# Orders of work written out item by item outside the loop, a wider tile of row maxima, and other orders inside the loop

## The diff under test

Outside the loop every engine now has a list of its own, in which each item names its pair (`k:b.1/f2` is the keys of batch b of pair 1, in duo2) and, on TensorE, its place in PSUM. There is one list for what runs ahead of the loop and one for what follows it. The set-up of the weights (load_*, set_*, split_*, scale_*, ffn*, ones, wout_t) consists of items of these lists too. Semaphore counts and the reader of a PSUM place are found from the whole written run. The load of the down weights moves from ScalarE's queue to SyncE's and has a semaphore of its own, and both gate and up loads are now issued by ScalarE. The copy of the transposed output weights moves from VectorE to ScalarE. The tile of row maxima is widened from 8 to 128 columns per block, is set to zero once, and is transposed whole. The orders in the loop are others, and the loop covers steps 12 to 31.

```diff
 BODY = 4
-SETUP_AT = (1, 15)
-SCALE_WEIGHTS_AT = (2, 0)
-FIRST_FULL = 5
-
-
+FIRST_FULL = 6
...
 PE_ORDER = orders("""
-    av:1a@4/w0 mt:a@3/n6 av:0b@4/w2 k:b@2/f0 s:3a@3/w3 s:2a@3/w1 mx:1b@2/w32 k:a@2/h0 av:0a@4/w1 g:a@3/h2
-    s:1a@3/w3 s:3b@3/w1 s:1b@3/w0 mx:0a@2/w32 s:0b@3/w1 av:1b@4/w0 g:b@2/h1 mx:0b@2/w32 down@6/n1 s:2b@3/w3
-    xt@5/n5 s:0a@3/w0 mx:1a@2/w13 mt:b@2/n4 gu:1@5/n5 yt@4/n1 gu:0@5/w1
+    gu:0@6/w1 av:1a@4/w3 mt:b@3/n1 yt@5/n0 av:0b@4/w2 mt:a@3/n6 k:b@2/f0 s:3a@3/w3 s:2a@3/w1 mx:1b@2/w32 k:a@2/h0
+    av:0a@4/w1 g:a@3/h2 s:1a@3/w3 s:3b@3/w1 s:1b@3/w0 mx:0a@2/w32 s:0b@3/w1 av:1b@4/w0 g:b@2/f1 mx:0b@2/w23
+    xt@5/n0 down@6/n1 s:0a@3/w2 s:2b@3/w1 gu:1@5/n0 mx:1a@2/w23
 """)
 ACT_ORDER = orders("""
-    exp:3b@4 exp:1b@4 exp:0b@4 p_hi:0b@4 p_hi:1b@4 p_hi:1a@4 g_hi:b@3 xn2@6 exp:2b@4 xt_hi@6 exp:0a@4 p_hi:3b@4
-    tanh:1@6 max_row:b@3 c_hi@1 p_hi:0a@4 h_hi:1@6 tanh:0@6 xn@1 max_row:a@3 x_hi@1 p_hi:2b@4 h_hi:0@6 k_hi:b@2
-    exp:3a@3 exp:2a@3 p_hi:3a@3 k_hi:a@2 p_hi:2a@3 g_hi:a@3 exp:1a@3
+    g_hi:a@4 exp:1a@4 exp:3b@4 exp:1b@4 c_hi@2 xn@2 exp:0b@4 xn2@6 p_hi:1b@4 g_hi:b@3 xt_hi@6 p_hi:0b@4 x_hi@2
+    exp:0a@4 exp:2b@4 tanh:1@6 p_hi:1a@4 p_hi:2b@4 p_hi:0a@4 h_hi:1@6 tanh:0@6 p_hi:3b@4 max_row:b@3 max_row:a@3
+    h_hi:0@6 k_hi:b@2 exp:3a@3 exp:2a@3 p_hi:3a@3 k_hi:a@2 p_hi:2a@3
 """)
 DVE_ORDER = orders("""
-    norm:0a@5 k_lo:a@3 g_lo:a@4 max:1a@3 max:0a@3 nmr2@6 rsum:1b@5 norm:1b@5 stats@0 max:0b@3 max:1b@3 finish@7
-    g_lo:b@3 xt_lo@6 nmr@1 max:2a@3 x2@5 gate:1@6 up:1@6 max:3a@3 stats2@5 h_lo:1@6 gate:0@6 rsum:1a@4 mean@0
-    norm:1a@4 up:0@6 rsum:0b@4 norm:0b@4 mean2@5 h_lo:0@6 eps2@5 eps@0 k_lo:b@2 max:3b@2 max:2b@2 rsum:0a@4
+    max:0b@3 g_lo:b@3 xt_lo@6 eps@1 max:1b@3 stats@0 finish@7 gate:1@6 max:3a@3 up:1@6 max:2a@3 h_lo:1@6 gate:0@6
+    rsum:1a@4 norm:1a@4 x2@5 up:0@6 rsum:0b@4 stats2@5 norm:0b@4 h_lo:0@6 k_lo:b@2 nmr@1 mean2@5 max:3b@2 max:2b@2
+    rsum:0a@4 eps2@5 norm:0a@4 k_lo:a@2 g_lo:a@3 max:1a@2 nmr2@5 max:0a@2 rsum:1b@4 norm:1b@4 mean@0
 """)
 POOL_ORDER = orders("""
-    c_lo@2 p_lo:2a@4 rstd@1 p_lo:0b@4 sum:0b@5 sum:1b@5 sum:2b@5 x_lo@2 p_lo:1b@4 p_lo:3b@4 p_lo:1a@4 p_lo:0a@4
-    p_lo:2b@4 rstd2@5 p_lo:3a@3 sum:0a@4 sum:1a@4 sum:2a@4
+    p_lo:3b@4 p_lo:3a@3 rstd2@5 p_lo:2a@3 sum:0a@4 sum:1a@4 c_lo@1 sum:0b@4 p_lo:1b@3 sum:2a@4 x_lo@1 sum:1b@4
+    p_lo:0b@3 sum:2b@4 p_lo:1a@3 rstd@0 p_lo:0a@3 p_lo:2b@3
 """)
 SP_ORDER = orders("""
-    load_c@1 move_hi:a@4 move_lo:a@4 move@3 move_hi:b@3 load_pair@4 move_lo:b@3 load_x@0 store@7
-""")
-
+    move_hi:b@3 load_x@0 move_lo:a@3 load_pair@5 move_lo:b@3 store@7 load_c@1 move@2 move_hi:a@2
+""")
+
+PE_BEFORE = script("""
+    set_a.0/n6 set_t.0/n2 set_b.0/n2 k:b.0/f3 k:a.0/f0 mx:1b.0/w12 mx:0a.0/w21 mx:0b.0/w03 ffn:3.0/n0 mt:b.0/n1
+    g:b.0/f1 mx:1a.0/w32 ffn:0.0/w0 mt:a.0/n6 k:b.1/f2 s:3a.0/w3 s:2a.0/w1 k:a.1/f0 mx:1b.1/w32 s:3b.0/w1 g:a.0/f2
+    s:1a.0/w1 s:1b.0/w3 s:0b.0/w0 mx:0a.1/w12 s:0a.0/w3 mx:0b.1/w20 g:b.1/h1 s:2b.0/w3 ffn:4.0/n0 mt:b.1/n1
...
+ACT_BEFORE = script("""
+    load_gu.0 xn.0 xn.1 x_hi.0 c_hi.0 x_hi.1 wout_t.0 c_hi.1 ones:0.0 ones:1.0 k_hi:b.0 k_hi:a.0 c_hi.2 xn.2
+    ffn_hi:3.0 max_row:b.0 g_hi:b.0 x_hi.2 ffn_hi:0.0 max_row:a.0 c_hi.3 k_hi:b.1 exp:3a.0 exp:2a.0 k_hi:a.1
...
+DVE_BEFORE = script("""
+    ones:3.0 ones:2.0 stats.0 mean.0 stats.1 eps.0 mean.1 eps.1 nmr.0 nmr.1 split_a.0 scale_gu.0 stats.2 mean.2
+    eps.2 split_b.0 nmr.2 k_lo:b.0 max:3b.0 max:2b.0 k_lo:a.0 max:1a.0 max:0b.0 max:1b.0 max:0a.0 ffn_lo:3.0
+    max:2a.0 max:3a.0 g_lo:b.0 ffn_lo:0.0 k_lo:b.1 stats.3 mean.3 max:3b.1 eps.3 k_lo:a.1 max:2b.1 nmr.3 g_lo:a.0
...
+POOL_BEFORE = script("""
+    rstd.0 rstd.1 c_lo.0 x_lo.0 x_lo.1 c_lo.1 rstd.2 c_lo.2 rstd.3 p_lo:2a.0 p_lo:3a.0 p_lo:1b.0 x_lo.2 p_lo:0b.0
...
+SP_BEFORE = script("""
+    load_qk.0 load_x.0 load_x.1 load_vo.0 load_c.0 load_pair.0 load_x.2 load_x.3 load_c.1 move.0 load_c.2 move.1
+    move_lo:b.0 move_hi:a.0 load_x.4 load_c.3 load_down.0 move_hi:b.0 move_lo:a.0 move_hi:a.1 move_lo:b.1
+    move_hi:b.1 move.2 move_lo:a.1 load_x.5 load_c.4 move_hi:a.2 move_hi:b.2 move_lo:a.2 load_pair.1 move.3
...
+PE_AFTER = script("""
...
+    g:a.30/f2 s:1a.30/w3 s:3b.30/w1 s:1b.30/w0 mx:0a.31/w23 s:0b.30/w1 av:1b.29/w0 mx:0b.31/w23 g:b.31/h1 xt.28/n0
+    down.27/n1 s:0a.30/w2 s:2b.30/w3 yt.29/n1 gu:1.28/n0 mt:b.31/n1 mx:1a.31/w23 gu:0.28/w1 mt:a.31/n5 av:1a.30/w3
+    s:3a.31/w2 s:2a.31/w3 av:0b.30/w2 av:0a.30/w0 av:1b.30/w3 g:a.31/f2 s:3b.31/w0 s:1b.31/w3 s:1a.31/w1 xt.29/n5
+    down.28/n1 s:0b.31/w3 gu:1.29/n4 yt.30/n0 s:0a.31/w3 s:2b.31/w1 av:1a.31/w0 gu:0.29/w3 av:0b.31/w0 av:0a.31/w2
+    av:1b.31/w1 xt.30/n1 down.29/n7 gu:1.30/n6 yt.31/n3 gu:0.30/w1 xt.31/n5 gu:1.31/n7 gu:0.31/w0 down.30/n6
+    down.31/n2
+""")
...
-        nmax = sb("nmax", [P, 2, IT, H], F16)
+
+        nmax = sb("nmax", [P, 2, IT, P], F16)
...
+        def whole_run(order, before, after):
+
+            loop = [(kind, k, who, t - lag, where) for t in range(2 * FIRST_FULL, 2 * LAST_FULL)
+                    for kind, k, who, lag, where in order]
+            return before + loop + after
+
+        RUNS = [whole_run(*parts) for parts in zip(ALL_ORDERS, ALL_BEFORE, ALL_AFTER)]
+        DONE, PLACE = {}, {}
+        for run in RUNS:
+            so_far = {}
+            for kind, k, who, pair, where in run:
+                if kind not in SETUP:
+                    so_far[kind] = so_far.get(kind, 0) + 1
+                    DONE[kind, k, who, pair] = so_far[kind]
+                PLACE[kind, k, who, pair] = where
...
+        def bank_free(pe, e, at):
+
+            run = RUNS[0]
+            if isinstance(e.g, int):
+                for kind, k, who, pair in readers_before(run, at, lambda pair: pair):
+                    if kind in SETUP:
+                        setup_read(pe, kind, k)
+                    else:
...
-        LAG_END = max(item[3] for order in ALL_ORDERS for item in order)
-        GROUPS = (NPAIR + LAG_END + 1) // 2
-        LAST_FULL = NPAIR // 2
-
-        def walk(eng, step):
-            for g in range(FIRST_FULL):
-                for t in range(2):
-                    step(g, t)
+        def walk(eng, engine, turn):
+
+            order, before, after, run = ALL_ORDERS[engine], ALL_BEFORE[engine], ALL_AFTER[engine], RUNS[engine]
+            nothing = ("", 0, "", 0, "")
+            for at, item in enumerate(before):
+                nxt = run[at + 1]
+                turn(scripted(item), item, at, scripted(nxt), nxt)
             with eng.Fori(FIRST_FULL, LAST_FULL) as g:
                 for t in range(2):
-                    step(g, t)
-            for g in range(LAST_FULL, GROUPS):
-                for t in range(2):
-                    step(g, t)
+                    for position, item in enumerate(order):
+                        nxt = order[position + 1] if position + 1 < len(order) else nothing
+                        turn(work(g, t, item), item, len(before) + t * len(order) + position, work(g, t, nxt), nxt)
+            for n, item in enumerate(after):
+                nxt = after[n + 1] if n + 1 < len(after) else nothing
+                turn(scripted(item), item, len(run) - len(after) + n, scripted(nxt), nxt)
...
-            load_x(At(0, 2, 0, NPAIR), 0)
-            load_c(At(0, 2, 0, NPAIR), 0)
-            sp.dma_start(wq_sb, wq.rearrange("(h d) c -> d h c", d=D)).then_inc(ld_a, 16)
-            for c in range(2):
-                sp.dma_start(wk2[:, :, c, :], kv[0]).then_inc(ld_a, 16)
-            sp.dma_start(wout_sb, wout).then_inc(ld_b, 16)
-            for c in range(2):
-                sp.dma_start(wv2[:, :, c, :], kv[1]).then_inc(ld_b, 16)
...
+            def load_down(e, k):
+                down = down_w.rearrange("(k p) i -> p k i", p=P)
+                sp.dma_start(down_raw[:, :, 0:INTER], down).then_inc(ld_d, 16)
+                sp.dma_start(down_raw[:, :, INTER:INTER + TAIL], down[:, :, FT * P:INTER]).then_inc(ld_d, 16)
+                sp.dma_start(ds_col[:], down_s.rearrange("(k p) -> p k", p=P),
+                             allow_slow_non_contiguous=True).then_inc(ld_d, 16)
+                for n in range(2):
+                    sp.dma_start(bout_col[n * D:(n + 1) * D, :], bout.rearrange("(p a) -> p a", a=1)).then_inc(ld_d, 16)
...
-                    last = nc.tensor.transpose(dst[0:H, it * P:(it + 1) * P], nmax[:, e.off % 2, it, :], ident16[:])
+                    last = nc.tensor.transpose(dst[:, it * P:(it + 1) * P], nmax[:, e.off % 2, it, :], ident16[:])
...
+            def turn(e, item, at, nxt_e, nxt):
+                bank_free(pe, e, at)
+                does[item[0]](e, item[1], item[4])
+
+            pe.wait_ge(memset_done, 2)
+            walk(pe, 0, turn)
 
...
-            load_gate_or_up(act, 0)
-            down = down_w.rearrange("(k p) i -> p k i", p=P)
-            act.dma_start(down_raw[:, :, 0:INTER], down).then_inc(ld_f, 16)
```

(259 more changed lines are left out.)

212 lines of the change are left out of this document (174 added, 38 removed).

## The computation

```python
def xattn(x, context, Wq, Wkv, Wout, bout):       # x, context: (64, 64, 256)
    q = einsum('oc,bcn->bon', Wq, x)
    k, v = split(einsum('oc,bcm->bom', Wkv, context), 2, axis=1)
    q, k, v = split_heads(q), split_heads(k), split_heads(v)      # (b, 8, 64, 256)
    attn = softmax(einsum('bhdi,bhdj->bhij', q, k), axis=-1)
    out = einsum('bhij,bhdj->bhid', attn, v)
    out = transpose(out, (0, 1, 3, 2)).reshape(b, 512, -1)
    return einsum('oc,bcn->bon', Wout, out) + bout[None, :, None]

def ffn(x, gate_w, up_w, down_w, gate_s, up_s, down_s):           # 256 -> 704 -> 256
    g = einsum('th,ih->ti', xf, gate_w) * gate_s
    u = einsum('th,ih->ti', xf, up_w) * up_s
    return einsum('ti,hi->th', silu(g) * u, down_w) * down_s

x = x + xattn(layernorm(x), ctx, Wq, Wkv, Wout, bout)
x = x + ffn(layernorm(x), gate_w, up_w, down_w, gate_s, up_s, down_s)
```

## The kernel as it stood

| | before |
|---|---|
| time, median of 3 | 911.92 us |
| time of the profiled execution | 912.12 us |
| span of the profiled execution | 910.3 us |
| PE busy (TensorE matmul) | 844.8 us, 93% |
| DVE busy (VectorE) | 755.7 us, 83% |
| ACT busy (ScalarE) | 775.1 us, 85% |
| POOL busy (GpSimd) | 770.4 us, 85% |
| chain that ended last, by engine | PE 70%, DVE 17%, issue 7%, ACT 3% |

### Profiler output for the unedited kernel

One profiled execution on the slowest core, in us unless ns is written; L12 is line 12 of the kernel. 1 busy time (PEld: TensorE's weight loads), 2 busy tenths in 40 slices (PEclk: granted clock), 3 DMA queues, 4 the chain that ended last, 5 costly groups with the idle time before them and its releaser, 6 DMA issues.

```text
span 910.3 us, 32695 instructions
## 1 busy us (share of the span) xinstructions
PE 844.8 (93%) x12458; PEld 648.1 (71%) x12458; DVE 755.7 (83%) x1280; ACT 775.1 (85%) x1035; POOL 770.4 (85%) x585
## 2 busy tenths in 40 slices
PE   3478999999999999999999999999999999999875
PEld 3146677777777777777777777777777777777774
DVE  3778898898888888888888888888888889888553
ACT  3299999989999999999989999999999999998831
POOL 1159999999989999999999999999999999998880
PEclk9999999999999999999999999999999999999997
DMA  7443424443442444334334443343344433432100
GB/s 167 115 103 94 102 67 111 112 103 81 106 100 70 97 109 109 95 77 109 85 81 99 109 109 87 86 109 81 79 105 109 109 76 97 99 76 72 43 13 12
DMA packets 68134, 83.50 MB, mean 92 GB/s; under 512 B 13104, under 2 KB 39088, under 8 KB 68080
## 3 DMA queue, kind: packets, MB, share of 16 engines
q1 hardware_dynamic: 65632, 81.24, 36.3%
q10 hardware_dynamic: 2448, 1.51, 0.7%
HBM read 15.60 MB, written 4.19 MB: 22 GB/s over the span
## 4 chain that ended last, share of the span: by engine, by line
PE 70%; DVE 17%; issue 7%; ACT 3%; SPq 1%; ACTq 1%; DMA 1%; DVEq 0%; POOL 0%; POOLq 0%
PE duo L490 11%; PE duo L491 11%; PE duo L502 8%; PE duo L603 7%; PE duo L614 7%; PE duo L520 5%; PE duo L522 4%; PE duo L521 4%; PE duo L562 4%; DVE nmax L797 3%; DVE heads L813 3%; DVE late L881 3%; PE duo L541 2%; PE duo L556 2%; DVE duo L889 2%
## 5 line engine op out<-in xcount | busy, mean ns | idle before, releaser
L970 POOL TENSOR_TENSOR p_lo<-p_f,p_hi 128x1024 f16<-128x1024 f32 x256 | 540.8, 2134 | 73.5 <-ACT p_hi L636 73.5
L797 DVE TENSOR_REDUCE nmax<-duo 128x4 f16<-128x1024 f32 x256 | 304.2, 1220 | 55.8 <-PE duo L502 51.2
L661 ACT ACTIVATE p_f<-duo 128x1024 f32<-128x1024 f32 x256 | 255.1, 1026 | 29.4 <-PE duo L491 25.4
L636 ACT ACTIVATE p_hi<-p_f 128x1024 f16<-128x1024 f32 x256 | 262.0, 1047 | 2.9
L490 PE MATMUL duo<-xc,km 128*128 128x256 f16 x1024 | 238.8, 274 | 9.1 <-DVE nmax L797 4.2
L491 PE MATMUL duo<-xc,km 72*128 72x256 f16 x1024 | 238.3, 273 | 0.0
L520 PE MATMUL duo<-g_hi,p_hi 128*128 128x65 f16 x2048 | 198.8, 194 | 2.9 <-DVE late L902 1.7
L521 PE MATMUL duo<-g_lo,p_hi 128*128 128x64 f16 x2048 | 198.5, 192 | 0.0
L522 PE MATMUL duo<-g_hi,p_lo 128*128 128x65 f16 x2048 | 198.3, 193 | 0.0
L520 PEld LDWEIGHTS duo<-g_hi,p_hi 128*128 128x128 f16 x2048 | 186.3, 97 | 8.1 <-DVE late L902 1.9
L521 PEld LDWEIGHTS duo<-g_lo,p_hi 128*128 128x128 f16 x2048 | 186.3, 98 | 0.7
(11 more groups left out here) (93 smaller groups left out, 1327.0 us busy)
## 6 DMA issues: line engine op xcount, KB each, us to landing
km<-kk_hi SPq DMA_DIRECT2D x128, 256.0 KB, 3.7
km<-kk_lo SPq DMA_DIRECT2D x128, 128.0 KB, 3.6
xc<-stage SPq DMA_DIRECT2D x64, 128.0 KB, 2.7
x_in<-in_x_dram SPq DMA_DIRECT2D x32, 128.0 KB, 2.7
c_in<-in_ctx_dram SPq DMA_DIRECT2D x32, 128.0 KB, 2.1
xc<-stage SPq DMA_DIRECT2D x64, 64.0 KB, 2.5
x_pair<-in_x_dram SPq DMA_DIRECT2D x32, 128.0 KB, 3.7
out_dram<-late SPq DMA_DIRECT2D x32, 128.0 KB, 1.7
```

The lines of the kernel that those rows point to most:

```text
L636: return nc.scalar.activation(o, i, ACT.Copy)
L661: nc.scalar.activation(p_f[:, e.off % 2, u].rearrange("p h n -> p (h n)"), in_bank("s", e, u), ACT.Exp).then_inc(done["exp"], 1)
L797: V.tensor_reduce(nmax[:, e.off % 2, it, 4 * odd:4 * odd + 4], in_bank("mx", e, it, odd).rearrange("p (h n) -> p h n", n=N), AX_X, ALU.max ...
L970: G.tensor_tensor(row(p_lo[:, e.off % 2, u]), row(p_f[:, e.off % 2, u]), row(p_hi[:, e.off % 2, u]), ALU.subtract).then_inc(done["p_lo"], 1)
```

## Timing with the edit

New time over old: 1.036, so slower.

The kernel after took 947.3 us (median of 4 runs, 944.16 to 950.58), beside 913.47 us for the kernel before on the same chips. The ratio is 1.036 with a 95% interval of 1.033 to 1.040, so the change made the kernel slower. The profiled execution took 950.58 us, its span is 948.8 us, and its mean granted TensorE clock is 0.959, against 0.994 before.

A forecast was written before the change was run, and what follows sets the result against it. The prediction took the kernel as bound by TensorE away from its ends, with idle time at both ends. It summed 911.9 - 12 (start) - 5 (end) - 1 (loop) = 894 us, range 883 to 906.

The forecast's parts named there:

- The strongest way to the other side: In the loop: the new order meets waits the old had not; 1 us lost per pair over some 20 pairs, giving 915 us.
- the 18 won: The 18 us that the forecast counted as won at the ends, which losses in the loop could eat.
- a gain of 1 us for the loop: Middle of the span: the loop order may fill part of the 12 us idle there, 1 us, with no certainty of sign.
- slower 0.07: Whole kernel: the chance given to a result slower by over 0.5%; faster by over 0.5% had 0.87.
- Some 12 us were to be won at the start: Ahead of the loop: second input issued third, down weights put off, keys of pair 0 started early; 8 to 15 us, likeliest 12.
- 5 at the end: Last pairs: feed-forward work laid across each other and mixed with attention of pair 31; 5 us of the 17.2 idle.
- some 12 us in 700: Between the ends: time without a matmul on TensorE, against near 50 us in the first three and last two stretches.
- The padded maxima: Transposes of row maxima: they keep their 128 transposes of 219 ns; nothing put down for the wider weight load.

## Afterwards

### Why the prediction failed, and what was right in it

**The main cause.** The kernel became slower because the loop's TensorE code came to lie across eight blocks of 256 instructions where it had lain across seven. From then on every turn fetched its code anew, and TensorE stood still at the head of the loop for 5 to 6 us. Moving the changed kernel's code by 30 idle instructions, with no other edit, took it from 947.3 to 876.0 us (the shifted kernel, below) and its instruction fetches from 125 to 44. Moving it by 10 left it at 949.7 us with 125 fetches, in one run. Moving the old kernel's code by 160 gave the old order the same fault: 914.1 to 1008.6 us, fetches from 38 to 129.

**How a turn lost its time.** A turn of two pairs took about 59 us, against 52.2 us before and 51.2 us when shifted. Of the 7.9 us over the shifted kernel, about 5.7 are idle time of TensorE (6.4 us in a full turn, on the mean, against 0.8). The other 2.2 us are longer busy time, which is clock. After the stalls the granted clock stood at 0.50 (1.2 GHz) between 377 and 383 us and at 1.00 (2.4 GHz) behind that, where in the shifted loop it is 1.00 throughout. The some forty gate and up matmuls that ran in that state were 0.11 us apart in place of 0.055, about 2 us. By the Trainium skill, TensorE: Matmul & The Clock Gate, Part 1, those are the only two states of one core's clock gate, and idle time lowers it. The trace agrees: it has no other level than these two, and the clock fell at 376.2 us, at the end of a stall of 3.25 us, and rose at 383.0 us with TensorE at work again.

**The strongest way to the other side was said to be a loop order that meets new waits.** This named the right place, the loop, at a price near 1 us a pair, and the wrong mechanism. (Twenty pairs at 1 us, less the 18 won, make 914 us, not the 915 that was written.) The waits lay on nobody's semaphore. The new order has no such fault: shifted, its turn is 1 us shorter than the old one, 0.7 of it by the wider tile and some 0.3 by the order. The step that failed is the tacit one that, outside the items and their order, the loop would run as before. The sum had a gain of 1 us for the loop and no term for the fetching of its code; steps 12 to 31 took 60.8 us more, where the shifted kernel took 10.3 us less. The change wrote out two more steps ahead of the loop, which begins at step 12 in place of 10, and so moved the loop's first instruction by 1,491, which is 5.8 blocks; the page of before does not say how its code lay to the edges of the blocks. What the page does show is the instruction queue's count, 38, which for 9,859 instructions means that the loop was never fetched twice, and its trace has six packets in the loop's first turn, so seven blocks. That was a condition which the change could break, and the forecast did not count it among its risks: it gave slower 0.07.

**Some 12 us were to be won at the start, 5 at the end, 1 in the loop.** The direction was right for all three and the sizes were low. In the shifted kernel, which holds all of the change without the fault, the part ahead of step 12 is 14.6 us shorter (258.2 for 272.8), the part behind the loop 11.1 us (104.1 for 115.2) and the loop 10.3 us (512.0 for 522.3). Of the 10.3 us in the loop some 7 are the wider tile, which had no term in the sum, and some 3 the order. The end was mis-sized most among the terms for the ends: idle time of TensorE from the loop's end to its last matmul fell from 16.3 to 6.7 us, so the mixing of the last pairs filled 9.6 us where 5 were counted. The other 1.5 us are shorter busy time; the last 26 us of before had a granted clock of 0.78, the last 25 of the shifted kernel 1.00. Had the code lain well, 876.0 us would have been the result, 18 us below the forecast of 894 and outside its range on the fast side too. The idle time that the forecast put between the ends, some 12 us in 700, was 16.6 us in 785, which changes nothing in the sum.

**The padded maxima were to keep their transposes, and nothing was put down for them.** The transposes do keep their length, 219 ns. But the wide tile is a gain: with 8 columns again the shifted kernel took 885.0 us, 9.1 us more. In the old loop the matmuls on both sides of these transposes were some 0.1 us further apart than their columns need. The forecast asked only what the wider weight load would cost. The load itself does take longer, 99 ns for 84 ns, and this is not what counts. By the Trainium skill, TensorE: Matmul & The Clock Gate, Weight-path perf modes, the fast weight load is on when there are 128 weights and the type is not float32. The runs show that 128 columns are followed faster than 8; which path a load took is in no row, so the mechanism stays open.

**What stays open.** Eight blocks touched gave nine fetches a turn, so a block beyond the touched ones comes with them, most likely the one behind the loop's end; this was not tried. In straight code the packets come as TensorE passes an edge and it does not stop for them, which fits a fetch one block ahead. The runs show that the number of blocks touched, seven or eight, decided. The Trainium skill, Runtime: NRT & Kernel Launch, Instruction fetch mechanics, gives TensorE room for 2,048 instructions in blocks of 256, and says that a taken branch to code outside the two blocks at hand (it calls them pages) forces a fetch. One packet for 255 instructions agrees with the size of the blocks. The limit of two does not: the old loop of seven blocks ran eleven times, and no packet came from the start of its second turn to its end. By that room alone the loop of 1,642 would fit; seven and one ahead would make its eight blocks, which is an inference.

### What to carry to other kernels

When a loop gets slower at a regular distance and its first instruction waits for "issue", compare the instruction queue's packets with the length of the code: many more packets than blocks mean that the loop is fetched anew each turn. A few idle instructions ahead of the loop settle it in one run, and should be tried before an order is judged, since here the same order measured 947 or 876 us by nothing but its place in the instruction list. A change that only adds code ahead of a long loop is therefore not free of risk for that loop. The packets in a loop's first turn, plus one, count the blocks that it touches: seven before, eight after.

### What the hardware showed beyond expectation

- A TensorE loop of about 1,645 instructions ran from what the engine held when it touched seven blocks, and was fetched whole, nine packets a turn, when it touched eight. The price was 8 to 9 us a turn of 51 to 52, and the place alone decides: with the head of the loop 2 or 12 instructions ahead of an edge it was slow, 18 behind one it was fast.
- The fetch stalled TensorE twice at the back edge, 3.3 and 2.1 us, or once, 5.5 us, though the two packets that came in that turn's stalls took 1.5 and 0.9 us. Data transfers went on meanwhile: the DMA share was 0.43 and 0.40 in the two stalls (431.8 to 435.3 and 435.9 to 438.0 us). Whether they delayed the fetches was not tried.
- A transpose whose weights have 8 columns delayed its neighbours: 128 columns, sixteen times the data, made the kernel 9.1 us faster over its 128 transposes.
